# VectorE's and ScalarE's programs of an attention-pooling kernel start on a boundary of 128 instructions

**Profiler page.** How to read it: one execution, slowest core, us unless ns; L and a number is a source line. 1 busy time by engine, 2 the same in 40 slices (tenths; PEclk the granted TensorE clock), 3 DMA queues, 4 the chain that set the end, 5 groups by cost and what they waited for, 6 DMA issues and landing times.

```text
span 139.8 us, 6290 instructions
## 1 busy us (share of the span) xinstructions
PE 66.8 (48%) x1704; PEld 56.5 (40%) x1704; DVE 123.2 (88%) x1133; ACT 106.3 (76%) x674; POOL 120.3 (86%) x116
## 2 busy tenths in 40 slices
PE   3050003833565743434567644434458544485970
PEld 2020003632445633333447444433337444484840
DVE  1569898988989899989989899989899999999832
ACT  2276677884878798798878787998878898978460
POOL 7257659978899999999999999999999999998942
PEclk9999999999985799999975899999965999999999
DMA  4999999999999999999999999999999999993002
GB/s 99 444 425 428 434 423 414 423 440 414 421 426 423 423 418 432 422 420 425 428 425 425 436 425 421 421 436 425 421 413 417 422 417 414 407 410 121 5 5 75
DMA packets 6806, 52.87 MB, mean 378 GB/s; under 512 B 773, under 2 KB 1416, under 8 KB 3592
## 3 DMA queue, kind: packets, MB, share of 16 engines
q1 hardware_dynamic: 6336, 52.50, 90.1%
q10 hardware_dynamic: 456, 0.20, 0.5%
HBM read 52.43 MB, written 0.26 MB: 377 GB/s over the span
## 4 chain that ended last, share of the span: by engine, by line
DMA 51%; DVE 19%; issue 9%; POOL 7%; PE 6%; SPq 3%; ACT 3%; DVEq 1%; POOLq 0%; ACTq 0%
DMA x_slots<-r_padded_embeddings_dram 51%; DVE dve_prods L607 16%; PE partial_ps L506 5%; POOL pool_prods L322 5%; SPq L268 3%; POOL weights L331 2%; ACT pool_prods L385 2%; DVEq L607 1%; ACT probs L394 1%; DVE turned L631 1%; DVE neg_batch_max L636 0%; DVE neg_max L642 0%; PE raw_ps L526 0%; DVE seg_max L625 0%; ACT partial L420 0%
## 5 line engine op out<-in xcount | busy, mean ns | idle before, releaser
L607 DVE SCALAR_TENSOR_TENSOR dve_prods<-x_slots,vec_ps 128x128 f32<-128x128 f32 x516 | 114.0, 282 | 7.7 <-DMA x_slots<-r_padded_embeddings_dram 7.3
L385 ACT ACTIVATE pool_prods<-pool_prods 128x128 f32<-128x128 f32 x284 | 83.8, 297 | 24.2 <-POOL pool_prods L322 23.1
L322 POOL TENSOR_TENSOR pool_prods<-x_slots,w_rep 128x640 f32<-128x640 f32 (+2 forms) x64 | 88.3, 1401 | 13.4 <-DMA x_slots<-r_padded_embeddings_dram 13.3
L506 PE MATMUL partial_ps<-x_slots,weights 128*32 128x128 f32 x1600 | 62.2, 296 | 61.1 <-POOL weights L331 61.1
L506 PEld LDWEIGHTS partial_ps<-x_slots,weights 128*32 128x32 f32 x1600 | 51.5, 119 | 69.6 <-POOL weights L331 66.6
L385 ACT ACTIVATION_READ_ACCUMULATOR pool_prods<-pool_prods 128x1 f32 x284 | 53.2, 187 | 0.0
L607 DVE DVE_READ_ACCUMULATOR dve_prods<-x_slots,vec_ps 128x1 f32 x516 | 43.2, 84 | 0.0
L331 POOL TENSOR_TENSOR weights<-probs,sel 128x400 f32<-128x400 f32 x31 | 27.0, 871 | 0.5 <-ACT probs L394 0.5
L394 ACT ACTIVATE probs<-masked,neg_max 128x25 f32<-128x25 f32 x32 | 9.7, 304 | 1.5 <-DVE neg_max L642 1.4
L526 PE MATMUL raw_ps<-partial,fold 128*32 128x128 f32 x32 | 6.9, 302 | 0.7 <-ACT partial L420 0.7
L394 ACT ACTIVATION_READ_ACCUMULATOR probs<-masked,neg_max 128x1 f32 x32 | 6.0, 187 | 0.0
(11 more groups left out here) (54 smaller groups left out, 29.4 us busy)
## 6 DMA issues: line engine op xcount, KB each, us to landing
x_slots<-r_padded_embeddings_dram SPq DMA_DIRECT2D x25, 1600.0 KB, 13.5
x_slots<-r_padded_embeddings_dram SPq DMA_DIRECT2D x4, 832.0 KB, 13.2
x_slots<-r_padded_embeddings_dram SPq DMA_DIRECT2D x4, 768.0 KB, 11.6
x_slots<-r_padded_embeddings_dram SPq DMA_DIRECT2D x5, 512.0 KB, 11.3
x_slots<-r_padded_embeddings_dram SPq DMA_DIRECT2D x3, 576.0 KB, 12.0
x_slots<-r_padded_embeddings_dram SPq DMA_DIRECT2D x1, 320.0 KB, 13.2
x_slots<-r_padded_embeddings_dram SPq DMA_DIRECT2D x1, 192.0 KB, 13.3
out_dram<-result ACTq DMA_DIRECT2D x1, 192.0 KB, 2.1
```

The lines of the kernel that those rows point to most:

```text
L322: pool.tensor_tensor(pool_prods[:, i % 2, lo - first:hi - first, :], xs[i % SLOTS][:, lo:hi, :], w_rep[:, :].unsqueeze(1).to_broadcast([P, ...
L385: done = act.activation(prods, prods, ACT.Copy, accum_out=scores[:, i % BUFS, j:j + 1])
L506: done = pe.matmul(into[PB * q:PB * (q + 1), 0:D], weights[:, b, j, :], xs[i % SLOTS][:, j, :], start=(m < GROUPS), stop=(m >= 2 * ROWS - ...
L607: done = dve.scalar_tensor_tensor(dve_prods[:, h, n, :], row_of(k, m, j), 1.0, w_ps, ALU.mult, ALU.mult, accum_out=scores[:, b, j:j + 1])
```

**Starting point.**

| What | Before |
|---|---|
| time, median of 3 runs | 141.67 us (141.64 to 141.74) |
| the profiled execution's own time | 141.59 us |
| its span | 139.8 us |
| VectorE busy | 123.2 us, 88% |
| GpSimd busy | 120.3 us, 86% |
| ScalarE busy | 106.3 us, 76% |
| TensorE matmul busy | 66.8 us, 48% |
| DMA over the span | 52.87 MB, mean 378 GB/s |

**Task.**

```python
B, L, D = 512, 200, 128                                  # float32
scores = jnp.einsum('bld,d->bl', padded_embeddings, w_att) + b_att[0]
mask = jnp.arange(L)[None, :] < lengths[:, None]
scores = jnp.where(mask, scores, -jnp.inf)
attn = jax.nn.softmax(scores, axis=-1)
pooled = jnp.einsum('bld,bl->bd', padded_embeddings, attn)
mu = jnp.mean(pooled, axis=-1, keepdims=True)
var = jnp.var(pooled, axis=-1, keepdims=True)
return (pooled - mu) * jax.lax.rsqrt(var + 1e-5) * ln_gamma + ln_beta
```

**Modification.**

```diff
+FETCH_BLOCK = 128
...
         @block.scalar
         def _(act):
+
+            act.addr_align(FETCH_BLOCK, offset=0, max_nops=0)
             act.dma_start(rows_in[:, 0:D], row_vector(w_att)).then_inc(w_landed, 16)
             act.dma_start(len_i[:, :], len_tiles).then_inc(len_landed, 16)
...
         @block.vector
         def _(dve):
+            dve.addr_align(FETCH_BLOCK, offset=0, max_nops=0)
 
             def expand_lengths():
```

**Outcome.** Change in run time: +1.0%.

The changed kernel takes 143.10 us (143.01 to 143.13, 4 runs) against 141.65 us (141.56 to 141.74): a ratio of 1.0101, 95% interval 1.0084 to 1.0119, so 1.4 us slower. The profiled execution took 143.11 us, with a span of 141.4 us against 139.8.

What follows compares the result with a forecast made beforehand. Loads bound the kernel for most of its span, VectorE's own pace after 101.30 us. Minus 0.1 us at most there, plus 0 to 0.1 us at the start, meant no change: 141.7 us, range 141.1 to 142.6.

Steps and rivals of the forecast that it cites:

- VectorE lost nothing to fetch before and could gain nothing: VectorE's waits: only 0.2 us in one gap unexplained, so a gain of 0.1 us at most after 101.30 us.
- the back edge into tile 26: VectorE's loop, behind the loads: rows 0.25 us apart against 0.21, so a back edge costs some 0.04 us.
- back edges that stall for 1.1 us each: VectorE's loop crosses one boundary more; one or two stalls in the backlog add 1.1 us, giving 142.9 us; slower had 0.25.
- The wait of 1.11 us at 32.01 us: VectorE's first back edge: might hide a fetch, but a gain there ends in the next wait for a load.
- It adds one branch at the start of each program: Start of the programs: one added branch each, costing plus 0 to 0.1 us.
- fetches are few: Instruction queues: 7 packets, 0.11 MB, on the busier one.
- a covered start: VectorE waits 1.16 us for its first rows, until 4.77 us, so a start some tenths later is covered.

**Why the prediction was wrong.**

It forecast no change, 141.7 us within 141.1 to 142.6; the kernel took 143.10 us.

**Right: nothing in the steady code changes.** It was argued that VectorE lost nothing to fetch before and could gain nothing. VectorE's rows still follow each other by 0.21 us, and the back edge into tile 26 costs about nothing after as before (a tile of 3.33 us without a chain after; before, 3.38). One back edge, into tile 6, did cost 0.2 us more: the tile before it took 3.55 us, against 3.33 us with ScalarE's directive alone. The way it named to a slower time, back edges that stall for 1.1 us each, did not happen. That its time, 142.9 us, is close to the measured one is luck. The wait of 1.11 us at 32.01 us, from which it took that price, was no stall at a back edge: it was for the last part of tile 6's load, which landed at 31.79 us, 1.3 us behind the other parts.

**Wrong: "It adds one branch at the start of each program", plus 0 to 0.1 us.** This is the step that failed. The start was priced as one branch, and a delay of some tenths as covered by VectorE's wait of 1.16 us for its first rows. The branch was covered: VectorE's first instruction came 0.6 us later (1.47 us against 0.90), its second at 2.16 us against 2.17. But moving the two programs to the next block of 128 instructions added two fetches of 8 KB of code, at 1.86 and 3.49 us, just as the first loads of x were filling the DMA engines; before, the first fetch after the start was at 15.97 us. The rows on DMA queues were read as "fetches are few", by the sum of the busier queue, which has 7 packets before and after; the two new ones are on the other queue, 9 after 7. What counted was when a fetch falls and what it falls among.

**The main cause: VectorE's extra fetch makes one of the 16 parts of every load later.** A load of x raises its semaphore in 16 parts, and VectorE begins a tile only behind the last. With VectorE's directive alone the kernel took 143.10 us, all of the slowdown. The last part of the first load of x then came at 5.85 us instead of 4.66, and the last part of tile 24 at 102.64 instead of 101.03, while the other parts came within 0.3 us of before. VectorE started tile 24 at 102.91 us instead of 101.30, and from there its own pace sets the end. Held back until VectorE had made its first sum, by when the fetch was over, the loads of x had their last part 0.16 us behind the one before it at tile 24 and not 1.37, and the kernel took 143.40 us, 1.6 us over before for loads that began 1.7 us later: that shows the collision to be the cause, and not the code's place as such. With the filling executed and no branch, the fetch came at 7.86 us, the late part appeared only from then on, and the time was 142.74 us: that shows it not to be the branch.

Late parts as such are not new. Before, the last part of a load lay 0.3 us behind the eighth of its 16 at tile 0 and 1.7 us behind at tiles 12 to 24; with VectorE's directive alone it was 1.4 and 3.2 us. In both kernels the lateness came in steps, with fetches of code, and what was lost was not made good. That the steps of one kernel fell on one and the same part is inferred from their sizes: the traces do not name the DMA engine behind a part.

The Trainium skill, "Runtime: NRT & Kernel Launch", section "Instruction fetch mechanics", has engines fetch their code in blocks by DMA while they run, at a cost "mostly hidden". The trace agrees on the fetches and not on the cost here: one more of 8 KB, at a moment when the loads of x keep all DMA engines busy, cost 1.4 us.

**A second cause beneath the same end: ScalarE's late load of the weights.** With ScalarE's directive alone the issue of that load lasted 3.30 us instead of 0.55, the weights came at 9.33 us instead of 2.21, and the kernel took 142.57 us. VectorE's first row was 6.0 us late, and three small operations on the lengths, 0.16, 0.16 and 0.21 us before, took 1.24, 1.19 and 1.50 us, with GpSimd multiplying beside them, which it had not done when they ran before: 3.4 us more. Tile 1 so started 8.5 us late. VectorE, faster than the loads, made good 7.1 us of it by no longer waiting for x, and started tile 24 at 102.62 us. Holding the small loads back with no directive at all gave 142.17 us, so a late load costs time by itself. Why the issue lasts so long stays open. That ScalarE waits for its own fetch does not fit well: with its directive alone the only fetch had ended at 3.59 us, 1.0 us before the issue did, and with the directive behind the small loads ScalarE's next instruction was 0.5 us late and not 3.

**Why the two do not add.** VectorE starts tile 24 at the later of two times: when it has worked off the tiles before, and when the last part has landed. In the changed kernel the first is 103.01 us and the last part comes at 102.44 us. So in the changed kernel it is VectorE's backlog that ends last there, by 0.57 us, and the late part stands just behind it. Put right only one of them, ScalarE's load, by moving its directive behind the small loads, and the kernel still took 142.89 us, with VectorE waiting for the late part again; leave out VectorE's directive, and it took 142.57 us.

**The chances** leaned on a covered start: 0.25 for slower was too low for a change whose single action was where code lies, at the one moment when small transfers decide when the work begins.

**What to carry to other kernels.**

Moving a program in memory is not free of traffic: look when its code is fetched and what DMAs run then, above all in the first microseconds, where a load of 512 bytes whose issue ended 3.3 us later (4.64 us against 1.36) came 7.1 us later. Where loads keep every DMA engine busy, read the landing by its parts: a load has landed with its slowest part, and a mean rate of 425 GB/s hides one part that is 1.4 us behind to the end. A burden on one part costs only where that part is the last to land: 32 KB more, loaded in four packets, kept one part of each load 1.0 us behind the eighth at tiles 4 to 9 and cost nothing (141.69 us), for other parts were later still. Before adding up two delays, ask at which wait they meet; the later one counts, and removing one of them may show almost nothing.

**What was not expected of the hardware.**

- One fetch of 8 KB takes 0.31 to 0.33 us in mid-stream, but 1.57 and 0.91 us among the first loads in the changed kernel. With VectorE's directive alone it took 0.46 us at 4.08 us, and the last part of the first load came 1.2 us later than before. Why a fetch of a few tenths can cost over a microsecond stays open.
- A part that has fallen behind in a stream of loads stays behind: before, by 1.67 us at tile 12 and at tile 24, against the eighth part; with VectorE's directive alone, by 3.31 and 3.23 us.
- VectorE's three smallest operations took 1.2 to 1.5 us instead of 0.16 to 0.21 while GpSimd multiplied, in all three kernels with late weights (the changed one, the one with ScalarE's directive alone, and the one with no directive and the small loads held back); the scoring of rows beside GpSimd kept its 0.21 us. In the row before and after:

```profile
9.05 0.16 DVE L553 CAST len_f<-len_i 32x16 f32<-32x16 int32 x1
```

```profile
11.01 8.19 POOL L323 TENSOR_TENSOR pool_prods<-x_slots,w_rep 128x640 f32<-128x640 f32 x6 [7.32 <-ACT w_rep L384]
```

GpSimd had no gap from 11.01 us on, and VectorE's three operations ran at 14.05 to 18.05 us; before, it was idle from about 9.0 to 11.26 us, when they ran.

- 61 executed instructions of filling moved VectorE's first instruction from 0.90 to 4.21 us: 54 ns each.
